# A decoder layer on one core: output weights split one a step, normalisation moved to step 3, and the last four tiles run in seventeen stages

### What is the reference?

```python
x = x + mamba2(layernorm(x))          # input products 512 -> 8192 gate, 8192 X, 8 x 128 B, 8 x 128 C, 128 dt
#   conv of 4 taps over time, silu; chunked state product per head with decay exp(cum_i - cum_j);
#   g = y * silu(gate); g = g * rsqrt(mean(g*g) per group of 1024 + 1e-5) * norm_w; out = g @ out_w.T
x = x + attention(layernorm(x), ctx, ctx, mask)   # 32 heads of 16, 8 key/value heads, softmax over 64 keys
x = x + lora_experts(layernorm(x))    # 4 experts of rank 16, the best 2 by logit, gates by softmax
```

### What does the change do?

Five things are changed. Output weights are split (first block) and loaded (later blocks) one in each of steps 0, 1, 4, 5, 6 and 7 and two in step 3, by a new `outs_of`. VectorE's `normal` of the next block's tile moves from step 1 to step 3, ahead of `decayed(1, n)`, and part of `softplus` moves from step 4 to steps 6 and 7. The softmax's maximum, subtraction and exponential are done by halves, each with its own semaphore, in the loop too. After the loop, the mean squares take the last two squares straight on TensorE, without GpSimd's two additions; the experts of the loop's last tile are started ahead of the last output products; and each of the four tiles is added into the residual as soon as its own output product is done. The end then runs in 17 stages per tile, which all engines issue in one order sorted by `STAGE_AT + 7 * tile`. `o_ring` lies at another place in on-chip memory, so that three of the tail's context loads need not wait for the last output product. The diff is cut: left out are renamed semaphores, the allocation, and the split of `attention_in` into two functions.

```diff
...
-        STAGES, LATE = 14, 9
+        STAGE_AT, TILE_STEP = (0, 50, 72, 96, 100, 105, 114, 113, 127, 137, 153, 171, 184, 192, 204, 214, 243), 7
 
         def waves(stage):
 
-            for w in range(STAGES + QT - 1):
-                if LATE + w < STAGES:
-                    stage(LATE + w, LOOP_TILES - 1, loop_tile, p_y[:, 0, :], p_y[:, 1, :])
-                for q in range(QT):
-                    if 0 <= w - q < STAGES:
-                        y0, y1 = ((p_in[0][:, :], p_in[1][:, :]), (p_out[0][:, :], p_out[1][:, :]),
-                                  (p_out[2][:, :], p_out[3][:, :]), (p_y[:, 0, :], p_y[:, 1, :]))[q]
-                        stage(w - q, LOOP_TILES + q, tail_tiles[q], y0, y1)
+            turns = [(at + TILE_STEP * q, q, k) for q in range(QT) for k, at in enumerate(STAGE_AT)]
+            for _, q, k in sorted(turns):
+                y0, y1 = ((p_in[0][:, :], p_in[1][:, :]), (p_y[:, 0, :], p_y[:, 1, :]),
+                          (p_out[0][:, :], p_out[1][:, :]), (p_out[2][:, :], p_out[3][:, :]))[q]
+                stage(k, q, LOOP_TILES + q, tail_tiles[q], y0, y1)
...
-            return (step - 1, step) if step % 2 == 1 and step > 0 else ()
+            return {2: (), 3: (2, 3)}.get(step, (step,) if step >= 0 else ())
...
-            sp.wait_ge(out_done, CPG * ITERS)
+            sp.wait_ge(gate_done, CPG * ITERS)
             for q in range(QT):
+                if q == 3:
+                    sp.wait_ge(sq_done, CPG * ITERS)
+                    sp.wait_ge(glo_done, CPG * ITERS)
...
             heads(CPG - 2, NTB - 1, GROUPS - 1, ITERS - 1)
             project(CPG - 3, NTB - 1, ITERS - 1)
+            y0 = p_y[:, 0, :]
+            pe.wait_ge(yread, CPG * ITERS)
+            experts_in(LOOP_TILES - 1, loop_tile, y0)
+
+            pe.wait_ge(ss_done, SUMS * ITERS - 2)
+            pe.wait_ge(sq_done, CPG * ITERS)
+            pe.sem_inc(hold, 1)
+            for h in range(QT):
+                tok = slice(h * P, (h + 1) * P)
+                mm(p_y[:, 1, h:h + 1], ss[:, tok], ones[:, :], True, False)
+                mm(p_y[:, 1, h:h + 1], g_sq[:, 0, tok], ones[:, :], False, False)
+                ins = mm(p_y[:, 1, h:h + 1], g_sq[:, 1, tok], ones[:, :], False, True)
+            ins.then_inc(ms_done, 1)
+            low_rank(LOOP_TILES - 1, loop_tile, y0)
             project(CPG - 2, NTB - 1, ITERS - 1)
-            mean_squares(ITERS - 1)
-            project(CPG - 1, NTB - 1, ITERS - 1)
-
-            def stage(k, t, S, y0, y1):
-
-                q = t - LOOP_TILES
+
+            c = CPG - 1
+            pe.wait_ge(o_ld[c % RING_O], 16 * ((CPG // RING_O) * (ITERS - 1 - GROUPS) + c // RING_O + 1))
+            pe.wait_ge(glo_done, CPG * ITERS)
+            for h in range(QT):
+                tok = slice(h * P, (h + 1) * P)
+                for j, (ga, wo) in enumerate(((g_hi, 0), (g_hi, 1), (g_lo, 0))):
+                    ins = mm(p_out[h][:, :], ga[:, c % 2, tok], o_ring[:, c % RING_O, wo, :], False, j == 2)
+                ins.then_inc(part_done, 1)
+            gated(LOOP_TILES - 1, loop_tile, y0)
+            delta(LOOP_TILES - 1, loop_tile, y0)
...
                 if k == 1:
                     pe.wait_ge(tail_in[q], 48)
-                    if q in (1, 2):
-                        pe.wait_ge(acc_done, ITERS)
-                    if q == 3:
+                    if q == 1:
                         pe.wait_ge(yo_done, LOOP_TILES)
-                    attention_in(t, S, y0, y1)
-                if k in (2, 3):
-                    scores(t, S, k - 2, (y0, y1))
-                if k in (6, 7):
-                    probs(t, S, k - 6, (y0, y1))
-                if k == 8:
+                    if q in (2, 3):
+                        pe.wait_ge(sum_done, 2 * q - 2)
+                    context_in(t, S, y1)
+                if k == 2:
+                    rows_in(t, S, y0)
...
-                copy(v, v, ACT.Exp).then_inc(pexp_done, 1)
+            def soft_exp(t, S, half):
+                act.wait_ge(sub_done[half], t + 1)
+                v = S.sc[:, half, :, :, :].rearrange("p j g t -> p (j g t)")
+                copy(v, v, ACT.Exp).then_inc(pexp_done[half], 1)
...
+            features(LOOP_TILES - 1, loop_tile, p_y[:, 0, :])
+            middle(LOOP_TILES - 1, loop_tile, p_y[:, 0, :])
+            gate_exp(LOOP_TILES - 1, loop_tile)
+            middle_by_rank(LOOP_TILES - 1, loop_tile, p_y[:, 0, :])
...
                 if k == 1:
-                    attention_in(t, S, y0, y1)
-                if k == 5:
-                    soft_exp(t, S)
-                if k in (6, 7):
-                    probs(t, S, k - 6, (y0, y1))
...
-                if k == 1 and tile is not None:
+                if k == 3 and tile is not None:
                     normal(tile, xt[:, :], xt[:, :], tile)
...
-                    maxima(t, S)
+                    for half in range(2):
+                        maxima(t, S, half)
...
-                if is_at(tb, g, 5) and k in (3, 4, 6, 7):
-                    softplus(tb + 1, {3: (2,), 4: (3,), 6: (4, 5), 7: (6, 7)}[k])
+                if is_at(tb, g, 5) and k in (3, 6, 7):
+                    softplus(tb + 1, {3: (2,), 6: (3,), 7: (4, 5, 6, 7)}[k])
...
-            def maxima(t, S):
-
-                dve.wait_ge(sc_done, 2 * t + 2)
-                V.tensor_reduce(S.mx[:, :], S.sc[:, :, :, :, :].rearrange("p h j g t -> p (h j g) t"), AX.X, ALU.max).then_inc(mx_done, 1)
+                ins.then_inc(sc_done[half], 1)
+
+            def maxima(t, S, half):
+
+                dve.wait_ge(sc_done[half], t + 1)
+                part = REP * KV // 2
+                V.tensor_reduce(S.mx[:, half * part:(half + 1) * part], S.sc[:, half, :, :, :].rearrange("p j g t -> p (j g) t"),
+                                AX.X, ALU.max).then_inc(mx_done[half], 1)
...
-                dve.wait_ge(pexp_done, t + 1)
+                for half in range(2):
+                    dve.wait_ge(pexp_done[half], t + 1)
...
                         variance(n - 1)
-                    if k == 3:
-                        decayed(1, n)
                     if k == 7 and not final(n):
                         clamped(0, n + 1)
                     early(k, tb, g)
+                    if k == 3:
+                        decayed(1, n)
                     x_tokens(k, n)
...
             iterations(dve, body)
+            expert_row(LOOP_TILES - 1, loop_tile)
             skipped(CPG - 2, ITERS - 1)
             skipped(CPG - 1, ITERS - 1)
             gated(CPG - 2, ITERS - 1)
             gated(CPG - 1, ITERS - 1)
             variance(ITERS - 1)
-            accumulate(NTB - 1, ITERS - 1)
-
-
-            def stage(k, t, S, y0, y1):
-
-                q = t - LOOP_TILES
-                x1 = acb[:, (NTB - 1) % 2, q, :] if q >= 0 else None
+            logits(LOOP_TILES - 1, loop_tile)
+            experts(LOOP_TILES - 1, loop_tile)
+
+            def accumulate_tile(q):
+
+                if q == 0:
+                    dve.wait_ge(out_done, CPG * ITERS - 1)
+                    dve.wait_ge(rms_done, ITERS)
+                dve.wait_ge(part_done, q + 1)
+                x1 = acb[:, (NTB - 1) % 2, q, :]
+                V.scalar_tensor_tensor(x1, p_out[q][:, :], rms[:, q:q + 1], x1, ALU.mult, ALU.add).then_inc(sum_done, 1)
+
+            def stage(k, q, t, S, y0, y1):
+
+                x1 = acb[:, (NTB - 1) % 2, q, :]
                 if k == 0:
-                    dve.wait_ge(acc_done, ITERS)
+                    accumulate_tile(q)
+                    dve.wait_ge(sum_done, q + 1)
                     moments_of(S, x1).then_inc(var1_done, 1)
-                if k == 1:
+                    if q == 1:
+                        result(LOOP_TILES - 1, loop_tile, p_y[:, 0, :])
+                if k == 2:
...
-                if k in (2, 3):
-                    scored(t, S, k - 2, (y0, y1))
-                if k == 4:
-                    maxima(t, S)
-                if k == 6:
+                if k in (3, 5):
+                    scored(t, S, k // 4, (y0, y1))
+                if k in (4, 6):
+                    maxima(t, S, k // 2 - 2)
...
-            def shifted(t, S):
-
-                pool.wait_ge(mx_done, t + 1)
-                v = S.sc[:, :, :, :, :].rearrange("p h j g t -> p (h j g) t")
-                T(v, v, S.mx[:, :].unsqueeze(2).broadcast_to([P, REP * KV, SEQ]), ALU.subtract).then_inc(sub_done, 1)
+            def shifted(t, S, half):
+
+                pool.wait_ge(mx_done[half], t + 1)
+                v, part = S.sc[:, half, :, :, :].rearrange("p j g t -> p (j g) t"), REP * KV // 2
+                T(v, v, S.mx[:, half * part:(half + 1) * part].unsqueeze(2).broadcast_to([P, part, SEQ]), ALU.subtract).then_inc(sub_done[half], 1)
...
                 if u is not None:
-                    shifted(u, S)
+                    for half in range(2):
+                        shifted(u, S, half)
...
             g_low(CPG - 2, ITERS - 1)
```

(131 more changed lines are left out.)

11 lines of the change are left out of this document (4 added, 7 removed).

### What did one profiled run look like?

One profiled execution on the slowest core, in us unless ns is written; L12 is line 12 of the kernel. 1 busy time (PEld: TensorE's weight loads), 2 busy tenths in 40 slices (PEclk: granted clock), 3 DMA queues, 4 the chain that ended last, 5 costly groups with the idle time before them and its releaser, 6 DMA issues.

```text
span 2980.4 us, 56255 instructions
## 1 busy us (share of the span) xinstructions
PE 2861.6 (96%) x22224; PEld 2292.7 (77%) x22224; DVE 2031.6 (68%) x3144; ACT 1454.3 (49%) x2168; POOL 1279.9 (43%) x820
## 2 busy tenths in 40 slices
PE   4899999999999999999999999999999999999986
PEld 3777777777878888787888878878887888888764
DVE  6677776886666766777666666677666666666656
ACT  3555556555443554445444454544544445454422
POOL 3466666676343334424324343423433342433332
PEclk8999999999999999999999999999999999999986
DMA  6777777877655555655655655555665555565510
GB/s 191 255 256 254 251 264 240 283 238 246 216 186 190 184 181 177 197 165 189 198 192 179 198 183 181 179 180 174 194 198 183 178 187 192 180 191 179 186 51 15
DMA packets 179268, 578.26 MB, mean 194 GB/s; under 512 B 25217, under 2 KB 31873, under 8 KB 170817
## 3 DMA queue, kind: packets, MB, share of 16 engines
q1 hardware_dynamic: 179008, 574.66, 58.8%
HBM read 460.29 MB, written 114.29 MB: 193 GB/s over the span
## 4 chain that ended last, share of the span: by engine, by line
PE 85%; DVE 9%; ACT 2%; issue 2%; POOL 1%; DMA 0%; DVEq 0%; SPq 0%; ACTq 0%; POOLq 0%
PE p_in L430 49%; PE p_out L430 22%; PE p_y L430 9%; PE p_in L509 4%; DVE cv L1157 2%; DVE o_ring L1101 1%; DVE t_y L1193 1%; PE p_y L609 1%; DVE decay L1170 1%; POOL ss L1503 0%; ACT cv L776 0%; POOL decay L1535 0%; DVE cum L1121 0%; DVE sc L1289 0%; ACT w_ring L776 0%
## 5 line engine op out<-in xcount | busy, mean ns | idle before, releaser
L430 PE MATMUL p_in<-xnb,w_ring 128*128 128x512 f32 x6912 | 1706.8, 400 | 25.5 <-DVE cv L1157 20.7
L430 PEld LDWEIGHTS p_in<-xnb,w_ring 128*128 128x128 f32 x6912 | 1278.3, 190 | 300.5 <-issue 26.1
L1157 DVE SCALAR_TENSOR_TENSOR cv<-p_in,cpar,cv 128x504 f32<-128x504 f32 (+2 forms) x960 | 704.4, 734 | 515.2 <-ACT cv L776 491.6
L1492 POOL TENSOR_TENSOR g_lo<-g_f,g_hi 128x512 fp32r<-128x512 f32 x256 | 333.6, 1303 | 1338.0 <-ACT g_hi L776 1338.0
L430 PE MATMUL p_out<-o_ring,g_hi 128*128 128x512 f32 x2048 | 648.9, 398 | 1.5 <-POOL g_lo L1492 1.5
L776 ACT ACTIVATE cv<-p_in,cpar 128x512 f32<-128x512 f32 x320 | 248.1, 775 | 696.4 <-PE p_in L430 620.7
L430 PEld LDWEIGHTS p_out<-o_ring,g_hi 128*128 128x128 f32 x2048 | 379.3, 188 | 89.7 <-issue 1.9
L430 PE MATMUL p_out<-o_ring,g_lo 128*128 128x512 f32 x1024 | 404.5, 395 | 0.0
L1181 DVE TENSOR_TENSOR x_tok<-p_in,dts 128x512 f32<-128x512 f32 x256 | 176.6, 690 | 294.4 <-PE p_in L509 292.7
L776 ACT ACTIVATE x_t<-cv 128x512 f32<-128x512 f32 x256 | 160.8, 628 | 341.9 <-DVE t_y L1193 317.0
L1503 POOL TENSOR_TENSOR ss<-ss,g_sq 128x512 f32<-128x512 f32 x192 | 312.1, 1625 | 7.5
(11 more groups left out here) (234 smaller groups left out, 2238.5 us busy)
## 6 DMA issues: line engine op xcount, KB each, us to landing
w_ring<-ws_scr SPq DMA_DIRECT2D x432, 512.0 KB, 3.5
o_ring<-ows_scr SPq DMA_DIRECT2D x192, 512.0 KB, 5.2
ws_scr<-w_ring SPq DMA_DIRECT2D x144, 512.0 KB, 4.9
decay<-cum_scr SPq DMA_DIRECT2D x128, 512.0 KB, 6.7
raw_w<-wt SPq DMA_DIRECT2D x144, 256.0 KB, 4.1
ows_scr<-o_ring SPq DMA_DIRECT2D x64, 512.0 KB, 6.1
raw_o<-owt SPq DMA_DIRECT2D x64, 256.5 KB, 5.5
acb<-x SPq DMA_DIRECT2D x3, 1024.0 KB, 6.2
```

The lines of the kernel that those rows point to most:

```text
L430: return nc.tensor.matmul(o, lhsT=l, rhs=r, start=first, stop=last)
L1157: ins = V.scalar_tensor_tensor(acc[:, :, t:SEQ], src[:, :, 0:SEQ - t], cpar[:, 5 * m + 3 - t:5 * m + 4 - t], acc[:, :, t:SEQ], ALU.mult, A ...
L1492: T(g_lo[:, c % 2, :], g_f[:, c % 2, :], g_hi[:, c % 2, :].bitcast(F32), ALU.subtract).then_inc(glo_done, 1)
```

### How fast was the old version?

| quantity | before |
|---|---|
| median of three runs | 2982.27 us |
| profiled execution, span | 2980.4 us |
| TensorE busy, whole span | 2861.6 us (96%) |
| VectorE busy, whole span | 2031.6 us (68%) |
| TensorE busy, 153 to 245 us (first block) | 88.21 of 92 us |
| TensorE busy, 785 to 1500 us (later blocks) | 712.37 of 715 us |
| from 2880 us to the end: TensorE busy | 65.2 of 101 us |
| from 2880 us to the end: VectorE busy | 68.2 of 101 us |
| TensorE granted clock, 785 to 2880 us | 1.00 |
| TensorE granted clock, 2880 to 2900 us and the last 21 us | 0.72, 0.50 |

### Faster or slower?

The kernel now needs 1.6% less time.

The changed kernel takes 2933.07 us (2932.25 to 2934.74), against 2981.35 us before on the same chip: a ratio of 0.9841, 95% interval 0.9826 to 0.9855, so 48 us less. Forecast were 29 us less, 2953 us, with 2939 us as the low end.

The account below looks back on a forecast made before the run. TensorE was taken to bound the loop until about 2880 us, then VectorE (68.2 busy of 101 us) and cross-engine latency. 16 us off the loop and 13 off the end made 29 us less: 2953 us, range 2939 to 2966.

Parts of the forecast that it names:

- the loop at 16 us: First block: TensorE's waits for gate copies and convolution shrink as VectorE's step 1 is relieved; 16 us less.
- the end at 13: After the loop: early experts and tile-by-tile additions about 2 + 7 us, VectorE's idle time 4 us; 13 us less.
- The later blocks: Loop after the first block: TensorE busy 712.37 of 715 us, so sparing VectorE there buys nothing.
- only as a risk: End: VectorE, strictly in the new sorted order, might wait at each stage for another engine; part of the 2990 us case.
- the 12 to 13 and the 3 forecast: First block: 12 to 13 us off TensorE's 17.6 us wait for gate copies, 3 off its 7.4 for the convolution.
- The reason given: First block, step 1: deviation wait 2.12 us, normalisation 1.44 and two splits 2.87 delay VectorE's convolution; some 5 us leave.
- step 3 has room for the normalisation: First block: VectorE's normalisation of the next block's tile fits into step 3; no separate cost was counted.
- The way to a slower time: Sorted order makes VectorE wait and step 3's normalisation delays TensorE's transposes: both gains lost, 2990 us; chance of slower 0.03.

### Why was the prediction right about the direction and wrong about the size?

**The measured outcome has three causes of similar size.** The time fell by 48 us, from 2981.35 to 2933.07. With everything but the loop's new order the kernel saved 36.2 us, of which 16.6 (13 to 22 by the interval) came with the new place of the output weights' ring `o_ring` alone, and so some 20 with the new end and the softmax by halves; the loop's new order alone saved 11.3. The prediction had named two of them, the loop at 16 us and the end at 13, and put the sum at 29 us. The medians of separate runs give these parts; the stretches below are those of the profiled executions, cut where VectorE reads an iteration's first state product.

**The later blocks: forecast 0, measured 12.7 us.** This is the step that failed most. The prediction said that TensorE is busy 712.37 of 715 us there, so that nothing given to VectorE buys time. That held for VectorE's work to within 2 us (the loop's new order alone took 1.8 us off these blocks), and is wrong as a bound for the change, because the change also moves `o_ring` from behind `w_ring` to behind `g_f`, which the prediction did not price. "Busy" does not mean that a matmul is as short as it can be. With the allocation line moved and nothing else, the median output matmul fell from 394 to 389 ns, the later blocks from 2017.4 to 2005.3 us, the last iteration from 86.63 to 86.15 us, and the kernel from 2980.88 to 2964.24 us. Exchanging the ring with another buffer of its size, all others in place, gave 2968.42 against 2981.70 us. The Trainium skill, in "SBUF — State Buffer", section "Who interferes with whom", says that TensorE has two SBUF read ports of its own and never waits on anyone. The runs show that the matmul's pace depends on where buffers lie, 394 against 389 ns, and not what it comes from; they neither bear out nor contradict that it waits on no other engine.

**The end, from the last iteration's state product on: forecast 13 us, measured 19.3.** The forecast had 9 us for starting the loop's last tile's experts early and for adding tile by tile, and 4 us out of VectorE's idle time, for GpSimd's two additions left out and the softmax by halves. The new order of the stages was in it only as a risk, at no gain. That is the step that failed here. VectorE's idle time between the first addition and the end fell from 31.6 to 15.8 us, and with the stages in equal steps, a tile one wave behind the other, all else as changed, it was 27.6: the 4 us without the order, and 11.8 with it. VectorE's work, which the forecast left at 68 us, was 61.9 after the first addition. The last tile's query was normalised 7.8 us after the first addition instead of 27.4, its last scores read after 28.6 instead of 39.5, its softmax done after 45.2 instead of 64.0, its result at 74.5 instead of 96.6 us. In the changed kernel VectorE normalises all four tiles before the first scores, and computes all four expert weights before the first result. With the stages in equal steps the end took 177.00 us instead of 165.69, the kernel 2946.93 instead of 2933.07, and the last scores came after 37.9 us, 1.6 us ahead of the kernel before. So of the 19.3 us all but the order gave 7.9 (184.95 to 177.00) and the order 11.3. How they would split against the old 14 stages is not known exactly, since the equal steps are not that old order: in them a tile's result follows its expert weights after one wave and not two, which costs a round trip of 5.3 us a tile where the old order's chain had 2.8. In the five traces with the old end this stretch took 183.1 to 185.2 us and in the two with the new one 163.4 and 165.7, so these figures are good to some 2 us. How the 7.9 us split between the early experts, the additions tile by tile and the halves was not tried.

**The first block: forecast 16 us, measured 15.0, but by another sum.** TensorE's wait for ScalarE's gate copies fell by 15.3 us (17.6 to 2.3) and that for the convolution by 3.0 (7.4 to 4.4), near the 12 to 13 and the 3 forecast. The reason given held: a late VectorE in step 1. With one of the two weight splits (1.4 us) taken out of that step and nothing else changed, the stall of 3.5 us fell to 2.0; with the normalisation out too, to 0.8 at most. Against that, the wait for ScalarE's `x_t` rose by 7.1 us, 6.2 of it in two iterations (next paragraph), and the statement that step 3 has room for the normalisation was wrong: TensorE now waits 4.6 us in all, four times, for the normalised tile. What made up for it is busy time, which the forecast did not count, so the nearness of 16 and 15.0 is in part luck. In the third iteration TensorE's 629 matmuls took 82.81 us instead of 85.11, with a mean granted clock of 1.00, the upper level of 2.4 GHz throughout, instead of 0.98. About 0.5 us of that is the new place, since with the loop's new order alone, also at 1.00, they took 83.36; the rest is the clock. Before, a stall of 3.5 us lay in this iteration, and part of it ran at the lower level of 1.2 GHz. The Trainium skill, in "TensorE: Matmul & The Clock Gate", section "What's actually happening", describes a gate that passes half the clock after idleness. By that rule a stall can cost more than its own length, and the traces agree in part: 2.65 us less idle time came with some 1.8 us less busy time beside the place's 0.5. But it did not always cost it: with the ring's place alone changed, a stall of 3.62 us left the third iteration at a clock of 1.00 (83.09 us busy), and one of the same length left the fourth at 0.96 (85.26).

**One iteration lost by the output weights one a step, which was not forecast.** The sixth of the first block went from 88.00 to 93.16 us. With that one line changed and nothing else it took 94.15 us; TensorE's idle time in it rose from 4.5 to 8.9 us, and its busy time by 1.8 as the mean clock fell from 1.00 to 0.98. The seventh took 93.77 instead of 92.85, within what it varies. In these two TensorE's wait for `x_t` rose from 4.0 to 10.2 us with the whole change. They carry the softplus as well: VectorE has 70 us of work in the sixth and 64 in the fourth. That this is why the split does harm there is an inference, and which split in which step does it was not tried. In the other six iterations of the first block the same line saved 12.7 us, so its net was 5.6 us in the profiled execution, and 4.1 in the medians (2980.88 to 2976.8).

**The way to a slower time that the prediction named** (the sorted order makes VectorE wait, and the normalisation in step 3 delays TensorE, 2990 us) did not come about: the sorted order gains against equal steps, and the delay by the normalisation is real but only 4.6 us.

### What carries over to other kernels?

An allocation that moves in a diff is a change of its own: look at the median matmul by form before and after, and run it alone, since here one line was worth 16.6 us in a kernel whose TensorE was already 96% busy. In a tail that is bound by latency across engines, try doing a stage for all tiles before the first tile's next one, above all where the round trip is longer than the stage's own work: here a result cost 5.3 us a tile one by one and 1.7 with all four in a row, and equal steps cost 11 us in all. When work is spread evenly over steps, check the iterations that carry something else too, because one rule gave 12.7 us to six iterations here and took 6.2 from another.

### What did the runs show of the hardware that was not expected?

- The duration of an fp32r matmul of 128x128 by 128x512 at full clock depended on the places of its buffers in on-chip memory: medians of 389, 392 and 394 to 395 ns for the same shape. With `o_ring` and `xnb0` exchanged, the input matmuls read 392 ns in the second block and 389 in the third, and the `g_lo` matmuls 389 and 395 ns with unchanged addresses of their own. What decides it stays open; no run tried places other than these three.
- Output matmuls one behind the other start every 233 ns (median, later blocks) in the kernel before and every 227 with the ring's place alone changed.
- The same stall of TensorE left different clocks behind it: after 3.5 to 3.6 us before the same transposes the iteration's mean granted clock was 1.00, 0.98 or 0.96, and in the third block a stall of 1.9 us left 0.98 with the place alone changed, where one of 1.8 had left 1.00 before.
- A wait of 1.8 us of TensorE for `x_t` lies in the sixth iteration of the second block and in that of the third, which took 89.60 and 89.59 us. With the loop's order alone both vanished (87.58 us). With the ring's place alone the first vanished (86.97 us) and the second stayed, and with the fall of the clock that iteration got longer (90.73 us). Two unrelated edits can remove the same stall, so its 2 us must not be counted twice, nor put down to one of them.
